# ScalarE instead of VectorE normalises the rows of all blocks but the first

### What does this kernel compute?

```python
def _layernorm(x, axis=-1, eps=1e-05):
    m = jnp.mean(x, axis=axis, keepdims=True)
    v = jnp.var(x, axis=axis, keepdims=True)
    return (x - m) / jnp.sqrt(v + eps)

xn = _layernorm(x, axis=-1)
x = x + _L0_attn_ref(xn, ...) + _L0_ffn_ref(xn, ...)
# in _L0_attn_ref, for q and k:
#   comb = einsum(dn, proj) - norm_sq
#   exp(comb - max(comb)) / sqrt(m) + EPS
```

### What was edited?

ScalarE computes `rstd * x + mean_off` for the rows of blocks 1 to 15, with `mean_off = -mean * rstd` made by VectorE in one instruction over a block's four tiles. Block 0 is still normalised by VectorE, with the old function. The four activations stand in step 0 of the block before, behind the exponential and ahead of the preparation of weights. On VectorE the instructions that choose experts now follow one another, the product behind the first of them.

```diff
--- before.py
+++ after.py
@@ -122,6 +122,7 @@
         xn = sb("xn", [P, NQ, BT, D])
         stat, mv = sb("stat", [P, BT, 6]), sb("mv", [P, PER, BT, 2])
         veps, rstd = sb("veps", [P, BT]), sb("rstd", [P, PER, BT])
+        mean_off = sb("mean_off", [P, PER, BT])
         xnT = sb("xnT", [P, PER, BW])
         part_hi = sb("part_hi", [P, NH, BW], F16)
         stack = sb("stack", [P, NQ, NH, BW], F16)
@@ -180,7 +181,7 @@
         w_sp, w_act, w_late, s_const, pow_const = sems("w_sp w_act w_late s_const pow_const")
         x_in = [sem(f"x_in{k}") for k in range(PER)]
 
-        stats_done, rstd_done, xn_ready = sems("stats_done rstd_done xn_ready")
+        stats_done, rstd_done, mean_off_done, xn_ready = sems("stats_done rstd_done mean_off_done xn_ready")
         xT_done, xT_kept, kT_done, khi_done, kst_ready = sems("xT_done xT_kept kT_done khi_done kst_ready")
         xT_all_kept = sem("xT_all_kept")
 
@@ -504,6 +505,15 @@
                 act.wait_ge(kT_done, b.n + 1)
                 nc.scalar.activation(stack[:, b.k, 0], xk[:, :], ACT.Identity, bias=bk_sb[:, 0:1]).then_inc(khi_done, 1)
 
+            def normalise(b):
+                act.wait_ge(mean_off_done, b.n)
+                if b.n >= NQ:
+                    act.wait_ge(scattered[b.q], 16 * K * BT * b.turn)
+                for t in range(BT):
+                    last = nc.scalar.activation(xn[:, b.q, t], xb[:, b.k, t], ACT.Identity, scale=rstd[:, b.k, t:t + 1],
+                                                bias=mean_off[:, b.k, t:t + 1])
+                last.then_inc(xn_ready, 1)
+
             def keep_key_max(b, t):
 
                 act.wait_ge(mxT_done, BT * b.n + t + 1)
@@ -557,6 +567,8 @@
                         key_exps(*at)
                     if s == KV_LAG and (at := step_of(b, s, KV_LAG + 1, BT)) and b.k == 0:
                         batch_take(at[0].batch)
+                    if nb and s == 0:
+                        normalise(nb)
                     if s == 0 and 1 <= b.n < 9:
                         first_layer(b.n - 1)
                     if s == 0 and 9 <= b.n < 13:
@@ -735,6 +747,11 @@
                                               scalar2=rstd[:, b.k, t:t + 1], op0=ALU.subtract, op1=ALU.mult)
                 if t == BT - 1:
                     ins.then_inc(xn_ready, 1)
+
+            def mean_times_rstd(b):
+                dve.wait_ge(rstd_done, b.n + 1)
+                nc.vector.scalar_tensor_tensor(out=mean_off[:, b.k], in0=mv[:, b.k, :, 0], scalar=-1.0, in1=rstd[:, b.k],
+                                               op0=ALU.mult, op1=ALU.mult).then_inc(mean_off_done, 1)
 
             def keys_low(b):
                 dve.wait_ge(khi_done, b.n + 1)
@@ -929,9 +946,9 @@
                     key_max_low(b, s)
                     if s == 0:
                         values(b, 1)
-                        for t in range(BT):
-                            if nb:
-                                normalise(nb, t)
+                        choose(b, 0)
+                        mean_times_rstd(nb)
+                        for t in range(1, BT):
                             choose(b, t)
                     if s == 1:
                         for n in range(6, CHOOSE):
```

### What does the profiler show before the change?

One profiled execution on the slowest core, in us unless ns is written; L12 is line 12 of the kernel. 1 busy time (PEld: TensorE's weight loads), 2 busy tenths in 40 slices (PEclk: granted clock), 3 DMA queues, 4 the chain that ended last, 5 costly groups with the idle time before them and its releaser, 6 DMA issues.

```text
span 572.0 us, 14235 instructions
## 1 busy us (share of the span) xinstructions
PE 505.2 (88%) x4784; PEld 296.4 (52%) x4784; DVE 466.8 (82%) x1344; ACT 319.6 (56%) x546; POOL 276.4 (48%) x315
## 2 busy tenths in 40 slices
PE   1888888888888886799999999989999999999992
PEld 1344443443434442589999999634444444444442
DVE  7798989889898978687777777679988999898953
ACT  1466566565656564434444444366676666766660
POOL 1076767777677767200000000076666666656571
PEclk9999999999999998899999999999999999999995
DMA  7511212121111114245555555412332333333431
GB/s 237 171 57 56 64 60 78 61 66 58 64 56 57 44 47 129 76 122 152 150 149 148 146 158 147 115 52 79 83 80 79 97 102 85 84 79 89 102 89 55
DMA packets 79620, 54.72 MB, mean 96 GB/s; under 512 B 8896, under 2 KB 74944, under 8 KB 79296
## 3 DMA queue, kind: packets, MB, share of 16 engines
q1 hardware_dynamic: 70352, 36.57, 22.7%
q0 software_dynamic: 8192, 16.79, 10.1%
q10 hardware_dynamic: 1008, 0.46, 0.3%
HBM read 29.94 MB, written 23.86 MB: 94 GB/s over the span
## 4 chain that ended last, share of the span: by engine, by line
PE 73%; DVE 13%; ACT 6%; issue 5%; POOL 3%; DVEq 0%; POOLq 0%; ACTq 0%
PE bank L1477 10%; PE pair L1368 7%; PE pair L1221 6%; PE pair L1211 6%; PE bank L1245 5%; PE bank L1379 5%; PE bank L1343 5%; PE pair L1234 3%; PE bank L1192 3%; PE bank L1201 3%; POOL v_space L473 3%; PE bank L1386 3%; PE pair L1458 3%; ACT mxT L510 2%; DVE mx L759 2%
## 5 line engine op out<-in xcount | busy, mean ns | idle before, releaser
L473 POOL DMA_INDIRECT v_space<-y_rows,slot x128 | 122.3, 955 | 42.9 <-issue 39.5
L423 POOL DMA_INDIRECT x_rows<-xn,slot x128 | 124.5, 973 | 37.0 <-issue 37.0
L996 DVE TENSOR_REDUCE mx<-pair 128x16 f32<-128x1024 f32 x64 | 78.0, 1221 | 17.0 <-PE pair L1211 16.9
L607 ACT ACTIVATE e_space<-pair 128x1024 f32<-128x1024 f32 x64 | 65.5, 1024 | 41.9 <-PE pair L1368 41.8
L759 DVE TENSOR_REDUCE mx<-pair 128x16 f32<-128x1024 f32 x64 | 78.0, 1218 | 6.2 <-PE pair L1221 5.5
L516 ACT ACTIVATE e_space<-pair 128x1024 f32<-128x1024 f32 x64 | 65.7, 1026 | 31.1 <-PE pair L1234 31.1
L460 POOL COPY slot<-y_slots 128x8 uint32<-128x8 uint32 x16 | 3.0, 188 | 160.0 <-DMA y_rows<-y_tile 137.4
L1477 PE MATMUL bank<-w_sb,hid 128*128 x568 | 75.2, 276 | 0.0
L1477 PEld LDWEIGHTS bank<-w_sb,hid 128*128 128x128 f32 x568 | 69.0, 192 | 1.7 <-issue 0.6
L660 ACT ACTIVATE xt_hi<-pair 128x256 f16<-128x256 f32 x71 | 27.2, 383 | 60.4 <-PE pair L1458 60.4
L1221 PE MATMUL pair<-key_hi,stack 64*128 64x512 f16 x256 | 51.0, 386 | 2.5 <-ACT e_space L516 1.3
(11 more groups left out here) (157 smaller groups left out, 1093.0 us busy)
## 6 DMA issues: line engine op xcount, KB each, us to landing
x_tile<-x_rows SPq DMA_DIRECT2D x71, 128.0 KB, 2.3
y_rows<-y_tile SPq DMA_DIRECT2D x71, 128.0 KB, 1.9
xb<-in_x SPq DMA_DIRECT2D x16, 256.0 KB
x_back<-in_x SPq DMA_DIRECT2D x16, 256.0 KB, 3.7
out<-res SPq DMA_DIRECT2D x16, 256.0 KB
w_sb<-in_w SPq DMA_DIRECT2D x2, 1024.0 KB, 6.7
x_rows<-xn,slot POOLq DMA_INDIRECT x128
v_space<-y_rows,slot POOLq DMA_INDIRECT x128
```

Source lines behind the costliest of these rows:

```text
L423: pool.indirect_dma_start(x_rows[:, :], bass.IndirectOffsetOnAxis(ap=slot[:, b.q, r * BT + t:r * BT + t + 1], axis=0), xn[:, b.q, t], None ...
L473: pool.indirect_dma_start(y_got[:, b.k, n], None, y_rows[:, :], bass.IndirectOffsetOnAxis(ap=slot[:, b.q, n:n + 1], axis=0)).then_inc(gath ...
L607: nc.scalar.activation(e_query[:, b.k, i], fm[:, :], ACT.Exp).then_inc(qs_free, 1)
L996: nc.vector.tensor_reduce(out=mx[:, t], in_=src[:, :].rearrange("p (h m) -> p h m", h=H), axis=AX.X, op=ALU.max, negate=True).then_inc(qmx ...
```

### What were the times without the change?

| | |
|---|---|
| time, median of 3 runs | 576.98 us (576.85 to 577.25) |
| the profiled execution: its time, its span | 574.06 us, 572.0 us |
| busy over the span | PE 505.2 us (88%), DVE 466.8 us (82%), ACT 319.6 us (56%), POOL 276.4 us (48%) |
| busy from 30 to 215 us of the span (185 us, within the first stage) | PE 156.98 us, DVE 164.27 us, ACT 113.80 us, POOL 133.39 us |
| chain that ended last, by engine | PE 73%, DVE 13%, ACT 6%, issue 5%, POOL 3% |

### Faster or slower?

The kernel now needs 5.0% more time.

The changed kernel takes 605.62 us (602.6 to 608.79, 4 runs) against 576.91 us; the ratio is 1.0502 (95% interval 1.0473 to 1.0531), 28.7 us slower. The profiled execution has a span of 607.0 us against 572.0 us.

A forecast was written before the change was run, and what follows sets the result against it. The prediction took TensorE's in-order chain, joined by one small ScalarE copy per step, as the bound. Delays of 15.5 us, cut to 12.5, less 2 us gain, gave 10.5 us more: 587.0 us, between 578 and 594.

The forecast's parts named there:

- lateness: Small ScalarE copy in each block: 0.5 us late in 3 blocks, 1.1 us in 8, about 1.3 us in 4; 15.5 us.
- the direction: Whole kernel: slower by over 0.2%, chance 0.79; within 0.2%, 0.06; faster by over 0.2%, 0.15.
- ScalarE's room of 1.16 us ahead of the copy: ScalarE from exponential's end at 109.20 to copy at 110.36; already holds a 0.62 us weight cast; four activations end near 110.85.
- The time of the product: VectorE's negated product, behind the logits copy and one selection instruction, is there at about 109.7; exponential ends at 109.20.
- the rival, VectorE as the pace: VectorE's backlog sets the pace in more blocks; half of 16 us comes back, giving 569 us; faster outcome's chance 0.15.
- the price of an activation, 0.31 us: ScalarE's new activations over 128 columns: 0.31 us each, so four take some 1.15 us.
- I take a fifth off for activations that overlap: Discount on the summed delay of ScalarE's copy for overlapping activations: 15.5 us becomes 12.5 us.
- 2 us of gain from VectorE: The chain passes VectorE in most blocks; only the few where VectorE is late gain, 2 us in all.
- The relief: VectorE loses four 343 ns instructions a block, 19.0 us for 56, and gains the product, 3 us in the rival's count.

### Why was the prediction wrong?

**What makes the kernel slower** is the work on ScalarE, put ahead of the copy of the transposed maximum that TensorE needs in every step. In each of the blocks of the first stage in which ScalarE also prepares weights (12 of 16), TensorE now waits 1.71 us or more for that copy where it waited 0.37 us; this wait is TensorE's hole. With four such activations a block added to the kernel before, on constants and without any change on VectorE, the hole was 1.14 us and the kernel took 587.5 us against 577.0. In the changed kernel the activations also wait 0.46 us for the small product that VectorE makes (`mean_off`), which widens the hole to 1.71 us, and behind such holes the granted clock fell to half. With the product made first the kernel took 590.0 us instead of 605.6. With the hole filled by matmuls that nobody reads, the clock stayed at full from 22 to 246 us and the stage ended 15.0 us sooner. So of the 33.2 us by which the first stage got longer, 18.2 us are lateness, 10.4 us are clock lost behind holes (against the same blocks with the hole filled), and 4.6 us are a longer stretch at the low rate at the start, which need not come from the change.

**Right: the direction, the place and the way lateness arises.** The prediction said that TensorE's chain of work depends on VectorE in few blocks only, that ScalarE's room of 1.16 us ahead of the copy is too small, and that whatever delays the small copy delays the step for good. The time of the product was right as well: it said that the product would come some 0.5 us behind the exponential, and ScalarE waited 0.46 us for it. That the rival, VectorE as the pace, was unlikely was right: with the rows of 12 of the 16 blocks not normalised at all the time was 576.8 us against 577.0.

**Mis-sized: lateness.** The prediction put 0.5 us on a block without a weight cast, 1.1 us on one with a cast of one instruction and 1.3 us on one with two. Measured were 0.61 and 0.82 us in the last two blocks, without a cast, then 1.34 us in most with one instruction and 1.43 us with two (14.68 against 13.25). The term that was off is the price of an activation, 0.31 us, taken from a pair that adds a bias of each row but has no scale. The new ones read both from memory: 481 ns each, four in 1.65 us instead of 1.15. With the scale made a constant they were 389 ns each and four took 1.26 us, so 0.31 held for the kind it was read from. The Trainium skill, page "ScalarE: Activation LUTs", section "What ACT_TABLE_LOAD costs", gives about 280 ns + 0.833 ns a column with the bias read through a pointer, about 93 ns more for each further pointer, and an overlap of some 93 ns between neighbours. For 128 columns an estimate from these figures of that page is 387 and 480 ns; this case's traces agree, with 389 and 481.

**Wrong: "I take a fifth off for activations that overlap".** The pair behind the 0.31 us already held the overlap. Even before that discount four times 0.31 us, which is 1.24, had been taken as 1.15. The prediction's own sum before the discount, 15.5 us, was nearer to the 18.2 us measured than the 12.5 us it went on with. (Its last step is off as well, by little: 577.0 and 10.5 us make 587.5, not 587.0.)

**Wrong: 2 us of gain from VectorE.** With most of the normalising taken out and nothing put on ScalarE the ratio was 0.9990 (0.9971 to 1.0009), no gain clear of zero. And with ScalarE's four activations in both, the blocks were the same within 0.01 us whether VectorE had its relief or not. The relief itself was overrated: the prediction took 19.0 us off VectorE for a product of perhaps 3 us, and VectorE's busy time fell by only 9.2 us. The normalising instructions had stood between selection instructions that need one another's results, and these start 0.35 us apart with one between and 0.22 us without.

**Missing, and the step that failed: the clock.** The prediction took every wait of TensorE at its own length, and so put what a wait does to TensorE's clock at nothing. It never asked for it, though the profile before showed matmuls at full clock throughout this stage. The hole grew from 0.37 to 1.71 us, and in five stretches behind such holes the granted clock was at half: three blocks took 16.3 to 16.5 us, and two with a shorter stretch 14.8 and 14.9 us, where blocks of their kind took 13.64 to 13.75 us at full clock. At the start, 512-column matmuls of the features still took 0.61 us each at 34.5 us and then 0.38 us; before, they had 0.39 us from 22.6 us on. That this belongs to the change is not shown: with VectorE's relief alone, and no wider hole, 512-column matmuls still took 0.61 us at 24.9 us. The Trainium skill, page "TensorE: Matmul & The Clock Gate", section "A second HAM failure mode: psum-queue depth-cycling", tells of a kernel in which frequent short idling of TensorE makes its clock swing between its two levels. Of this the traces show the swing, five stretches between 30 and 246 us, and that it went away when the hole was filled or cut to 1.13 us.

The sum with what was measured: 18.2 us of lateness, 10.4 us of clock behind holes and 4.6 us at the start are 33.2 us, and 1.8 us from behind the stage make the 35.0 us between the two profiled executions. The medians differ by 28.7 us; the profiled execution of the changed kernel was the slowest of its four (602.6 to 608.8 us). The lateness alone, 18.2 us, would already have passed the upper end of the range, 594 us.

What stays open is why the clock fell behind some of these holes and not behind others of the same length, and how much of the slow start comes from the change.

### What carries over to other kernels?

Before work is moved to an engine that is half idle, look for what the critical engine gets from it in each step: the room is the idle stretch just ahead of that one instruction (here 1.16 us, half of it taken by a weight cast), not the idle share of the engine. Price the moved instruction by a row with the same kinds of operands, here a scale and a bias both read from memory. And when a change widens a hole of TensorE, count its clock as well: here it added at least 10 us to 18.2 us of lateness, and having VectorE make the product 0.6 us sooner took 15.7 us of the 28.7 us away, by a smaller hole and a steadier clock together. Work taken from an engine can give back less than its own length: here VectorE lost some 18 us of instructions and 9 us of busy time.

### What did the runs show of the hardware?

- With a hole of 1.7 to 1.8 us in TensorE's work once in each block of some 14 us the granted clock fell to half for 3 to 7 us, in five places of the stage; with holes of 1.13 to 1.23 us at the same place, or with the hole filled, it stayed at 1.00 (from 36 to 212 us and from 22 to 246 us).
- Useless matmuls in a hole can pay: 90 of them more, and the kernel took 8.5 us less.
- At the start the row of the granted clock read 1.00 from 22 to 34 us of the changed kernel while 512-column matmuls took 0.61 us, the duration they have elsewhere at half clock; the duration of a known matmul tells more there than the row.
- An activation over 128 columns took 389 ns with a bias of each row and 481 ns with a scale of each row as well; the input's place (the row buffer or a constant) made no difference, 1.65 and 1.64 us for four.
- On VectorE two selection instructions, of which the second reads the result of the first, started 0.22 us apart; with another instruction of 0.34 us between them they started 0.35 us apart.
